# First attention: score products on 32-row strips, value products on 32-column strips

**Trace summary.** The page is one execution under the profiler, slowest core; times in us unless marked ns, Lnnn a source line. Parts: engine busy times, 40 slices in busy tenths (PEclk is TensorE's granted clock), DMA queues, the critical chain, the costliest instruction groups (busy, mean ns, idle before and its releaser), DMA issues.

```text
span 751.6 us, 11004 instructions; the slowest of 8 cores (733.0 to 751.6 us)
## 1 busy us (share of the span) xinstructions
PE 670.8 (89%) x3944; PEld 512.6 (68%) x3991; DVE 491.9 (65%) x1296; ACT 385.4 (51%) x975; POOL 172.7 (23%) x202
## 2 busy tenths in 40 slices
PE   7999999999999999878887876787899999999987
PEld 5898879897989897735444443444475766766656
DVE  3465365655565656578999999997745534557473
ACT  3665476756676756524443332322365746226565
POOL 5000040000000005025656755511302010012030
PEclk8999799999999999998999989789988888888999
DMA  7910000000000000000000000000000000000000
GB/s 204 262 45 2 1 0 2 1 1 1 2 1 1 2 1 1 1 1 1 1 0 1 0 1 1 0 1 0 1 1 1 0 1 1 1 0 1 1 1 8
DMA packets 5568, 10.39 MB, mean 14 GB/s; under 512 B 2150, under 2 KB 4618, under 8 KB 5258
## 3 DMA queue, kind: packets, MB, share of 16 engines
q1 hardware_dynamic: 5514, 9.69, 4.4%
HBM read 9.55 MB, written 0.13 MB: 13 GB/s over the span
## 4 chain that ended last, share of the span: by engine, by line
PE 56%; DVE 28%; ACT 7%; issue 7%; POOL 1%; SPq 1%; DMA 0%; POOLq 0%; DVEq 0%
PE bank L1664 10%; PE bank L1687 9%; PE bank L1674 6%; PE bank L1694 3%; DVE arena_setup L806 3%; PE bank L1968 2%; PE bank L1946 2%; PE bank L2051 2%; ACT bank L1461 2%; PE bank L1751 2%; PE bank L1961 2%; ACT arena_prob L1361 2%; DVE amax L792 1%; PE bank L1662 1%; DVE arena_setup L1042 1%
## 5 line engine op out<-in xcount | busy, mean ns | idle before, releaser
L720 DVE TENSOR_REDUCE nmax<-bank 128x2 f32<-128x512 f32 (+1 forms) x96 | 66.2, 689 | 113.1 <-PE bank L1664 112.9
L1694 PE MATMUL bank<-maskb,identb 128*128 128x512 bf16 x382 | 109.8, 412 | 3.3 <-DVE arena_history L731 1.2
L1352 ACT ACTIVATE arena_prob<-bank 128x512 f32<-128x512 f32 x96 | 57.3, 597 | 102.5 <-PE bank L1674 102.3
L1664 PE MATMUL bank<-arena_setup 128*128 128x256 f32 (+1 forms) x512 | 101.1, 331 | 1.3 <-issue 0.4
L1687 PEld LDWEIGHTS bank<-vaug,arena_prob 128*128 128x128 f32 x768 | 95.2, 195 | 1.7 <-DVE arena_history L731 1.2
L1687 PE MATMUL bank<-vaug,arena_prob 128*128 128x9 f32 x768 | 93.5, 249 | 0.9 <-DVE arena_history L731 0.9
L1361 ACT ACTIVATE arena_prob<-bank,nmax 128x128 f32<-128x128 f32 (+1 forms) x256 | 89.6, 423 | 5.3 <-DVE nmax L720 5.3
L1664 PEld LDWEIGHTS bank<-arena_setup 128*128 128x128 f32 x512 | 77.9, 192 | 4.5
L1694 PEld LDWEIGHTS bank<-maskb,identb 128*128 128x128 bf16 x414 | 43.6, 106 | 41.9 <-issue 22.3
L1674 PE MATMUL bank<-ident,arena_prob 128*128 128x128 f32 x384 | 59.1, 277 | 0.0
L1674 PEld LDWEIGHTS bank<-ident,arena_prob 128*128 128x128 f32 x384 | 48.2, 145 | 7.4 <-issue 1.9
(11 more groups left out here) (286 smaller groups left out, 1369.4 us busy)
## 6 DMA issues: line engine op xcount, KB each, us to landing
packF<-in_packF SPq DMA_DIRECT2D x1, 3122.0 KB
packG<-in_packG SPq DMA_DIRECT2D x1, 2560.0 KB, 12.1
X<-in_x_tiled SPq DMA_DIRECT2D x1, 768.0 KB, 6.0
arena_history<-in_const_masks_a SPq DMA_DIRECT2D x1, 512.0 KB, 7.5
X<-in_x_tiled SPq DMA_DIRECT2D x1, 256.0 KB, 3.2
arena_history<-in_const_rope SPq DMA_DIRECT2D x1, 256.0 KB
arena_history<-in_rows SPq DMA_DIRECT2D x1, 256.0 KB
arena_history<-in_const_masks_f SPq DMA_DIRECT2D x1, 192.0 KB
```

What stands on the lines that cost most here:

```text
L720: dve.tensor_reduce(out_[:, u, 0:heads], bank[u % banks][:, 0:heads * keys].rearrange("p (h k) -> p h k", k=keys), AX.X, ALU.max, negate=T ...
L1352: act.activation(probT[:, u % 2], bank[4 + u % 2][:], ACT.Copy).then_inc(sems["pt_copied"], 1)
L1664: ins = pe.matmul(bank[s % 2][:, n * keys:(n + 1) * keys], qT[:, i % 2, h // 4, t * P:(t + 1) * P], ckvZ[:, i % 2, h % 4, 0:keys], start=F ...
L1694: pe.matmul(bank[b][:], identb[:], maskb[:, 0], start=True, stop=True)
```

**Old kernel.**

| what | value |
|---|---|
| time, median of 3 runs (lowest, highest) | 753.07 us (751.28, 753.22) |
| span of the profiled execution, slowest core | 751.6 us |
| spans of its eight cores | 733.0 to 751.6 us |
| TensorE busy, share of the span | 670.8 us, 89% |
| VectorE, ScalarE busy | 491.9 us, 385.4 us |
| last value product of the stage starts at | 318.5 us |
| stretch 250 to 300 us: TensorE, VectorE, ScalarE busy | 47.94, 30.23, 32.46 us |
| stretch 236 to 273 us: TensorE, VectorE, ScalarE busy | 34.94, 21.99, 24.78 us |
| granted TensorE clock in 236 to 273 us | 1.00 |
| chain of waits over the span: score products, value products, turning | 10%, 9%, 6% |

**Computes.**

```python
k_eff = (W_dq.T @ W_uq.T @ W_uk).reshape(nh, hs, kvl)      # nh 16, hs 8, kvl 32
v_eff = (W_uv.T @ W_o.T).reshape(kvl, nh, hs).transpose(1, 0, 2)
c_kv = x @ W_dkv.T                                        # 32 latent numbers a token, shared by all heads
q_lat = jnp.einsum('bhtd,hdl->bhtl', q, k_eff)
attn = jnp.einsum('bhtl,bsl->bhts', q_lat, c_kv) / math.sqrt(hs)
attn = jax.nn.softmax(jnp.where(causal_mask[None, None], -jnp.inf, attn), axis=-1)
ctx = jnp.einsum('bhts,bsl->bhtl', attn, c_kv)
y = jnp.einsum('bhtl,hld->bhtd', ctx, v_eff)              # 8 channels a head
```

**Change tried.** Scores: the keys lie four times one above the other on the partitions (32 rows each), without zeros between. Unit u uses the 32 rows of strip u mod 4 for its queries and keys. Two units are issued together, on two strips, their products taking turns, into banks 0, 1 and 5 in rotation. What "head" a place stands for is renumbered by `head_of`.

Values: the values are stationary, in blocks of 32 columns (16 of padding and values, the 8 channels and the one at the block's start or middle), and the turned weights are streamed, 128 columns at a time, so that the result has channels on partitions, on the strip of 32 that the head has. Four heads of a unit lie on four strips, two heads on two. After twelve units VectorE copies the 128x512 result to SBUF, and four turnings bring it back.

The turned weights have one bank, not two. ScalarE copies the keys in one instruction instead of four. The end of a sequence's attention moves from slot 3 to slot 6 of the next sequence, and the nine links of the quantisation of x from slots 4 to 9 into slots 7 to 9. Setup work moves with them.

```diff
+SCORE_BANKS, WEIGHT_BANK, OUT_BANK, TURN_BANK = (0, 1, 5), 4, 7, 3
+VBLK = 32
+VPAD = VBLK // 2
...
-S_DOWN, S_GATE, S_UP, S_LAST_END = 0, 2, 3, 3
-S_LINKS, S_QUANTISED, S_TOKENS = 4, 10, 11
-
-
-
-
-G_WEIGHTS, S_SETUP_GATES, S_SETUP_REST = 5, 4, 8
+S_DOWN, S_GATE, S_UP, S_OUT_COPY, S_TURN, S_LAST_END = 0, 2, 3, 3, 5, 6
+S_LINKS, S_X_LINKS, S_QUANTISED, S_TOKENS = 4, 7, 10, 11
...
+def head_of(p):
+
+    return 8 * (p % 4 // 2) + 2 * (p // 4) + p % 2
...
+            def take_outputs(v, i):
+
+                dve.wait_ge(sems["pv_done"], v.at("pv_done", i, A_UNITS))
+                dve.tensor_copy(oT[:].rearrange("p a c -> p (a c)"), bank[OUT_BANK][:]).then_inc(sems["o_copied"], 1)
+
             def attn_end(v, i):
 
                 ch = Chain(dve, v, "dve_chain", i)
-                dve.wait_ge(sems["pv_done"], v.at("pv_done", i, A_UNITS))
-                o = bank[7][:, 0:NT * AH * 9].rearrange("p (t h d) -> p t h d", t=NT, d=9)
+                dve.wait_ge(sems["oT_psum"], v.at("oT_psum", i, 1))
+                o = bank[TURN_BANK][:].rearrange("p (t h d) -> p t h d", t=NT, d=16)
...
-                    for _ in range(links_by(s + 1) - links_by(s)):
+                    for _ in range(links_by(s + 1, S_X_LINKS) - links_by(s, S_X_LINKS)):
                         if x is not None:
                             qx.step(qch)
+                    for _ in range(links_by(s + 1, S_LINKS) - links_by(s, S_LINKS)):
...
-                for j in range(4):
-                    rows_ = slice(KVL * j, KVL * j + KVL)
-                    act.activation(ckvZ[rows_, i % 2, j], bank[6][rows_, 0:T], ACT.Copy)
-                act.activation(vaug[:, i % 2, :, :, 0:8], bank[6][:, T:T + NT * C].rearrange("p (t h d) -> p t h d", t=NT, d=8),
+                act.activation(ckv[:, i % 2], bank[6][:, 0:T], ACT.Copy)
+                act.activation(vblk[:, i % 2, :, :, 0:AHD], bank[6][:, T:T + NT * C].rearrange("p (t h d) -> p t h d", t=NT, d=8),
...
-                act.activation(probT[:, u % 2], bank[4 + u % 2][:], ACT.Copy).then_inc(sems["pt_copied"], 1)
+                act.activation(probT[:, u % 2], bank[WEIGHT_BANK][:], ACT.Copy).then_inc(sems["pt_copied"], 1)
...
             def attn_scores(v, i, s):
-                t, heads, keys = attn_unit(s, 4)
-
                 pe.wait_ge(sems["exp_ready"], v.at("exp_ready", i, s - 1))
-
-                own = slice(t * P, (t + 1) * P)
-                split = lambda a: a.rearrange("p (h k) -> p h k", k=keys)[:, :, own]
-                pe.matmul(split(bank[s % 2][:]), identb[:], split(maskb[:, t]), start=True, stop=True)
-                for n, h in enumerate(heads):
-                    ins = pe.matmul(bank[s % 2][:, n * keys:(n + 1) * keys], qT[:, i % 2, h // 4, t * P:(t + 1) * P],
-                                    ckvZ[:, i % 2, h % 4, 0:keys], start=False, stop=True, skip_group_check=True)
-                ins.then_inc(sems["s_ready"], 1)
+                products = []
+                for u in (s, s + 1):
+                    t, heads, keys = attn_unit(u, 4)
+                    b, rows_ = bank[SCORE_BANKS[u % 3]], slice(KVL * (u % 4), KVL * (u % 4) + KVL)
+                    own = slice(t * P, (t + 1) * P)
+                    split = lambda a: a.rearrange("p (h k) -> p h k", k=keys)[:, :, own]
+                    pe.matmul(split(b[:]), identb[:], split(maskb[:, t]), start=True, stop=True)
+                    products.append([(b[:, n * keys:(n + 1) * keys], qT[rows_, i % 2, h // 4, own], ckv[rows_, i % 2, 0:keys])
+                                     for n, h in enumerate(heads)])
+                for pair in itertools.zip_longest(*products):
+                    for k, product in enumerate(pair):
+                        if product is None:
+                            continue
+                        dst, q, keys_ = product
+                        ins = pe.matmul(dst, q, keys_, start=False, stop=True, skip_group_check=True)
+                        if product is products[k][-1]:
+                            ins.then_inc(sems["s_ready"], 1)
             def attn_transpose(v, i, u):
                 pe.wait_ge(sems["exp_ready"], v.at("exp_ready", i, u + 1))
-                pe.wait_ge(sems["pt_copied"], v.at("pt_copied", i, u - 1))
+                pe.wait_ge(sems["pt_copied"], v.at("pt_copied", i, u))
                 for n in range(4):
-                    ins = pe.transpose(bank[4 + u % 2][:, n * P:(n + 1) * P], prob[:, u % 2, n * P:(n + 1) * P], ident[:])
+                    ins = pe.transpose(bank[WEIGHT_BANK][:, n * P:(n + 1) * P], prob[:, u % 2, n * P:(n + 1) * P], ident[:])
                 ins.then_inc(sems["pt_ready"], 1)
             def attn_values(v, i, u):
@@ -1679,14 +1708,26 @@
                 t, heads, keys = attn_unit(u, 4)
                 if u == 0:
-                    pe.wait_ge(sems["o_used"], v.at("o_used", i, 0))
+                    pe.wait_ge(sems["o_copied"], v.at("o_copied", i, 0))
                 pe.wait_ge(sems["pt_copied"], v.at("pt_copied", i, u + 1))
-                for n in range(4):
-                    h, kt = heads[n * P // keys], n % (keys // P)
-                    o = (t * AH + h) * 9
-                    ins = pe.matmul(bank[7][:, o:o + 9], probT[:, u % 2, n * P:(n + 1) * P], vaug[:, i % 2, kt, h],
-                                    start=(u == 0 and n == 0), stop=(kt == keys // P - 1), skip_group_check=True)
+                tiles = keys // P
+                for kt in range(tiles):
+                    for m, p in enumerate(heads):
+                        n, h = m * tiles + kt, head_of(p)
+                        rows_, at = slice(32 * (p // 4), 32 * (p // 4) + 32), VBLK * h + VPAD * (1 - h % 2)
+                        o = T * (h // 8) + P * t
+                        ins = pe.matmul(bank[OUT_BANK][rows_, o:o + P], vpad[:, i % 2, kt, at:at + VBLK], probT[:, u % 2, n * P:(n + 1) * P],
+                                        start=(u == 0), stop=(kt == tiles - 1), skip_group_check=True)
                 ins.then_inc(sems["pv_done"], 1)
+
+            def turn_outputs(v, i):
+
+                pe.wait_ge(sems["o_copied"], v.at("o_copied", i, 1))
+                for half in range(2):
+                    for t in range(NT):
+                        at = T * t + P * half
+                        ins = pe.transpose(bank[TURN_BANK][:, at:at + P], oT[:, half, t * P:(t + 1) * P], ident[:])
+                ins.then_inc(sems["oT_psum"], 1)
...
-                        attn_scores(v, i, s)
+                        if s % 2 == 0:
+                            attn_scores(v, i, s)
                     if s == S_DOWN and inside(i - 3) is not None:
                         q_down(vp, i - 3, bank[2])
                     if s == S_GATE and h is not None:
@@ -2083,7 +2125,12 @@
                         q_gate(vp, h, 1, P_BANKS)
                     if i < NB and s == S_UP and h is not None:
                         q_up(vp, h, P_BANKS)
+                    if i < NB and s == S_TURN and x is not None:
+                        if h is not None:
+                            pe.wait_ge(vp.sem("h_ready"), vp.at("h_ready", h, 1))
+                        turn_outputs(v, x)
                     if i == 1 and s == S_SETUP_GATES:
+                        pe.wait_ge(sems["o_used"], v.at("o_used", x, 1))
                         setup_gates()
                     if i == 1 and s == S_SETUP_REST:
                         setup_rest()
@@ -2104,9 +2151,11 @@
                     if 2 <= g < A_UNITS * NB + 2:
                         attn_transpose(v, *divmod(g - 2, A_UNITS))
                         if i == NB:
-                            keep_clock(g % 2, KEEP["attn_end"])
+                            keep_clock(SCORE_BANKS[(g - 2) % 3], KEEP["attn_end"])
                     if g >= 3:
                         attn_values(v, *divmod(g - 3, A_UNITS))
+                pe.wait_ge(vp.sem("silu_ready"), vp.at("silu_ready", NB - 2, NT))
+                turn_outputs(v, NB - 1)
```

More of the change, by code:

```diff
@@ L5 @@
+import itertools
 from contextlib import ExitStack
@@ L148, with links_by @@
 S_NEXT_X, S_NEXT_KV, S_NEXT_Q = 3, 5, (7, 9)
-S_DOWN, S_GATE, S_UP, S_LAST_END = 0, 2, 3, 3
-S_LINKS, S_QUANTISED, S_TOKENS = 4, 10, 11
-G_WEIGHTS, S_SETUP_GATES, S_SETUP_REST = 5, 4, 8
+S_DOWN, S_GATE, S_UP, S_OUT_COPY, S_TURN, S_LAST_END = 0, 2, 3, 3, 5, 6
+S_LINKS, S_X_LINKS, S_QUANTISED, S_TOKENS = 4, 7, 10, 11
+G_WEIGHTS, S_SETUP_GATES, S_SETUP_REST = 5, 7, 9
 FIRST_SLOTS = 2
 FIRST_Q_BANKS = (4, 7)
-def links_by(step):
-    return max(0, min(Q_LINKS, -(-Q_LINKS * (step - S_LINKS) // (S_QUANTISED - S_LINKS))))
+def links_by(step, first):
+    return max(0, min(Q_LINKS, -(-Q_LINKS * (step - first) // (S_QUANTISED - first))))
+def head_of(p):
+    return 8 * (p % 4 // 2) + 2 * (p // 4) + p % 2
 def attn_unit(u, groups):
@@ L182 @@
         "s_ready": A_UNITS, "max_ready": A_UNITS, "exp_ready": A_UNITS, "pt_ready": A_UNITS,
-        "pt_copied": A_UNITS, "pv_done": A_UNITS, "o_used": 1,
```

(46 more changed lines are left out.)

**After the run.** Slower: a run takes 2.4% more time than it did.

The kernel takes 768.6 us (median of four runs, 766.6 to 778.3) where the kernel before takes 753.1 us. The ratio is 1.0235 (95% interval 1.0131 to 1.0339): slower, since the interval lies wholly above 1, where 704 us was forecast. Whether it is more than 2% slower the interval leaves open.

A forecast was written before the change was run, and what follows sets the result against it. TensorE was taken to bound the first attention stage. A net 8.2 us saved a sequence, 65 us for eight, less 16 us taken back for the other engines, left 49 us: 704 us, range 686 to 728 us.

The forecast's parts named there:

- The granted clock: TensorE's clock in the first attention stage: its fall through gaps was named only in the slower case, 765 us, chance 0.11.
- the sum: First attention stage, per sequence: scores save 3.4 us, values 5.2 us, turning back costs 0.44 us; net 8.2 us.
- the way to the other side: Strips do not overlap, values cost 0.87 not 0.79 us, turning back adds, clock falls: 765 us; slower chance 0.11.
- Strips run beside each other: Score and value products on different strips overlap: two units' scores share one's time, 0.43 us saved a unit.
- TensorE bounds the stage: In the first attention stage, value and score products stand end to end in the chain, 0.79 and 0.86 us a unit.
- Scores of units with 128 keys: Four units a sequence: as many stationary loads remain, each of 128 columns, so no saving was counted.
- 8.2 us saved a sequence: Net TensorE saving in the first attention stage from scores and values, less turning back; 65 us for eight sequences.
- turning back: Extra TensorE step returning the value result to its old layout, expected to cost 0.44 us a sequence.
- 2 us a sequence taken back for the other engines: Part of the saving lost to ScalarE and VectorE work and waits with one weight bank: 16 us in all.

The follow-up runs named there:

- The late order alone: Kernel before, with only residual and statistics moved from slot 3 to 6 and x's quantisation links from slots 4 to 9 into 7 to 9: 755.1 us, ratio 1.0011.

**Why the prediction was wrong.**

The kernel became 2.35% slower, 768.6 against 753.1 us, where 704 us was forecast (49 us less than before).

The main cause of the outcome is TensorE's granted clock. In the first attention stage the time at half clock rose from 15.4 to 71.7 us (median of the cores), and the stage from 289.5 to 309.6 us; the rest of the kernel kept its 423.4 us. What such time costs can be read from like sequences: in the kernel before, 3.4 us at half clock cost 1.6 us (37.0 to 38.6 us); after the change, 17.1 us more cost 6.9 us (38.3 to 45.2 us). At 0.40 to 0.47 us for each, the 56.3 us more cost 23 to 26 us (an estimate), more than the whole loss. With the two longest waits of each sequence filled by mask products the time at half clock fell to 25.1 us and the stage by 14.4 us; none of the 32 sequences in the steady part had half clock any more. So what starts the low clock there is waits: TensorE was busy 2.01 of 4 us while VectorE finished the quantisation, and the next 8 us had clock 0.50. In another kernel the clock stayed low without waits: with only the score step on 32-row strips and the value products of nine columns left as they were, 200.8 us of the stage had half clock, on one core 40 us on end with TensorE busy for all 40.00 of them, and the kernel took 819.6 us; the same pairs with full rows had 44.4 us and took 768.3 us. Whether strips also lengthen the low clock of the changed kernel once a wait has started it is not shown.

Step by step (a stage has eight sequences, and the slots 0 to 11 of a sequence are the places of its twelve units):

- **The granted clock, for which the sum had no term: missing.** Only the way to the other side named it. It measured 56.3 us more at half clock, 23 to 26 us of time.
- **Strips run beside each other: right.** Two units' scores took 1.09 to 1.11 us, one unit's took 0.86 us before.
- **TensorE bounds the stage: right before the change, no longer after it.** Its part of the chain of waits fell from 56% to 43% of the span, VectorE's rose from 28% to 40%.
- **Scores of units with 128 keys, for which nothing was counted: wrong, on the cautious side.** The pair took 1.09 us where two units with full rows take 1.78 us: the stationary loads ran side by side too. The Trainium skill, "TensorEngine Tiling (Array Packing)", section Key Properties, says so of loads in different tiles, and the trace agrees.
- **8.2 us saved a sequence: mis-sized.** The sum left out what it costs TensorE to go from one division of the array to another, which it does six times in two units. With the value step on strips and the scores unpaired, mask, scores and turning took 0.21, 1.06 and 0.59 us against 0.12, 0.86 and 0.44 us. After the change two plain units at the full clock take 3.59 us (masks 0.32, scores 1.11, turnings 0.60 and 0.44, values twice 0.56) where they took 4.44 us: 0.43 us saved a unit, against 0.79 us in the sum (0.43 for scores, 0.36 for values). Over the twelve units of a sequence the scores fell from 10.4 to 6.6 us and the values from 9.5 to 5.9 us, while masks rose from 1.9 to 2.4 us and turnings from 5.3 to 6.2 us; with 0.7 us for turning back (0.44 in the sum), 5.3 us are saved.
- **2 us a sequence taken back for the other engines: mis-sized, it is 5.0 us.** At the full clock almost nothing is left of the 5.3 us. A sequence with 3.4 us at half clock took 38.3 us; less 1.6 us that is 36.7 us, an estimate, against 37.0 us, so that 0.3 us arrive. From 242.0 to 255.3 us of the profiled core the chain runs through VectorE alone: maxima, the sequence's end, the statistics, the quantisation, all behind one another, and TensorE then waits 2.6 us; in slot 3 it waits 3.0 us for ScalarE's exponentials, table load and silu (1.7 us before). With the quantisation of x left out but for one block, 0.7 to 1.2 us a sequence came back, of 1.3 us that VectorE had less to do. The late order alone and the single bank alone, each put into the kernel before, cost nothing (37.0 us a sequence) while TensorE had its old work; pairs with full rows cost 1.3 us. How the 5.0 us divide among these waits is not shown.
- **The three together.** 2.9 us a sequence saved less and 3.0 us taken back more make 23 and 24 us over eight sequences; with the clock's 23 to 26 us that is 70 to 73 us, an estimate. By the stage the forecast missed by 69 us (49 less forecast, 20.1 more measured).
- **The way to the other side, given a chance of 0.11.** It said 765 us, near the time by luck, for a reason that did not occur (strips that do not overlap). The fall of the clock stood in it as an addition; it needed no such failure, and its 23 to 26 us were far more than the 2 to 3 us over eight sequences that arrived of the saving at the full clock.

What stays open: whether the idle part of the array or the changes between divisions kept the clock low in the kernel with the score step alone on strips, and how the pairs with full rows lose their 1.3 us.

**What to carry to other kernels.**

A faster TensorE is worth only what the next engine leaves of it, and the wait that it gains may cost it half of its clock afterwards: read, in the same stage, how long the chain through the other engines is without TensorE (here 13 of 38 us), before counting the saving. Packing small products on strips saves array time, but each change between divisions costs 0.1 to 0.2 us here, so steps of 0.4 to 1.1 us that alternate with full-array ones lose up to half of the gain (0.43 instead of 0.79 us a plain unit); put many of one kind together. Full rows filled with zeros can be the faster choice if they keep the clock at 2.4 GHz (768.3 against 819.6 us here, with the same pairs).

**What the runs showed of the hardware.**

- A granted clock of 0.50 for 40 us on end while TensorE was busy for all 40.00 us, mainly with three steps in turn: scores of 32 rows, turnings, and value products of nine columns. With full rows in the scores the same program had 0.93 in the same stretch on core 0. With the same scores on strips, value products of 128 columns on strips and the waits filled, the granted clock of a steady sequence was 1.00.
- A granted clock of 0.81 for 159 us on two cores (4 and 5) of the kernel before, in the second layer, while cores 6 and 7 had 1.00 in the same stretch; why is not shown. The kernel before with one bank had such a stretch on all eight cores. The stretch of core 4 and of core 6, both before:

```profile
535.00:695.00 160.00, 154.60 (x812) 110.88 (x824) 90.13 (x233) 82.39 (x226) 23.17 (x15) 0.81 0.00 1
```

```profile
535.00:695.00 160.00, 147.15 (x920) 104.70 (x921) 91.86 (x255) 89.00 (x244) 19.55 (x16) 1.00 0.00 1
```

- Four records on one 32-row strip took 1.06 us between full-array steps, eight on two strips 1.06 to 1.11 us, and four with full rows 0.86 us.
- At 128 columns the eight value records took 0.36 us on four strips and 0.56 us on two; before, eight records of nine columns took 0.79 us.
